# A bias row of a graph layer: added to the stored input in the first pass, or by a matmul in the last

### What is the reference?

```python
def reference(x, src, dst, ...):
    xn = _layernorm(x)
    x = x + gnn(xn, src, dst, ...)            # three graph layers, rows normalised to length 1
          + mix(xn[None], ...)[0]             # linear attention: phi_q, kv, ksum; "return out @ Wp + bp"
    x = x + ffn(_layernorm(x)[None], ...)[0]  # gate over 8 experts, the best two of them
    return x
```

### What was edited?

The first pass loads `bp` early; GpSimd adds it to the four `x` tiles of a group after they have been normalised, and SyncE stores the sums in a new DRAM tensor `xb`, from which the last pass loads. The next `x` load waits until these stores have landed, and stands behind the `xn` stores too. In the last pass the matmul `one x bp` and the preparation of `bp` go, and TensorE does the mix product ahead of the output product.

```diff
--- before.py
+++ after.py
@@ -305,6 +305,9 @@
                         sp.dma_start(g_raw[d * R:(d + 1) * R, i, m * P + d * R:m * P + (d + 1) * R],
                                      arg[f"L0_mix_{z}G{m + 1}"]).then_inc(g_in, 16)
 
+            for l in range(3):
+                sp.dma_start(k.bias[:, l, :], arg["L0_gnn_b"][l:l + 1, :].partition_broadcast(P)).then_inc(rows_in, 16)
+            sp.dma_start(k.bp[:, :], arg["L0_mix_bp"].rearrange("(o n) -> o n", o=1).partition_broadcast(P)).then_inc(rows_in, 16)
             sp.dma_start(k.drow[0:PT, 0:E].bitcast(I32), arg["dst"].rearrange("(o e) -> o e", o=1).partition_broadcast(PT)).then_inc(edges_in, 16)
             sp.dma_start(k.edge_dst[:, :].bitcast(I32), arg["dst"].rearrange("(t p) -> p t", p=PT)).then_inc(edges_in, 16)
             sp.dma_start(k.edge_src[:, :].bitcast(I32), arg["src"].rearrange("(t p) -> p t", p=PT)).then_inc(edges_in, 16)
@@ -312,19 +315,21 @@
             sp.wait_ge(filled, 1)
             sp.dma_start(k.dst_sorted[E:E + 2, :].rearrange("(a e) o -> a (e o)", a=1), no_dst[:, :]).then_inc(fills_out, 16)
             wt.load(sp, 2)
-            for l in range(3):
-                sp.dma_start(k.bias[:, l, :], arg["L0_gnn_b"][l:l + 1, :].partition_broadcast(P)).then_inc(rows_in, 16)
-            sp.dma_start(k.bp[:, :], arg["L0_mix_bp"].rearrange("(o n) -> o n", o=1).partition_broadcast(P)).then_inc(rows_in, 16)
 
             def body(g):
+                sp.wait_ge(xb_done, J * (g + 1))
+                alone(sp, w.sp_waited)
+                for i in range(2):
+                    store_pair(sp, k.xb, x, g, 2 * i, xb_out)
                 sp.wait_ge(xn_done, J * (g + 1))
                 alone(sp, w.sp_waited)
-                if not is_last(g):
-
-                    load_group(sp, x, arg["x"], g + 1, x_in)
-
                 for i in range(2):
                     store_pair(sp, k.hs[0], xn, g, 2 * i, xn_out)
+                if not is_last(g):
+                    sp.wait_ge(xb_out, 64 * (g + 1))
+                    alone(sp, w.sp_waited)
+                    load_group(sp, x, arg["x"], g + 1, x_in)
+
                 for i in range(2):
                     sp.wait_ge(p1_done, J * g + 2 * i + 2)
                     alone(sp, w.sp_waited)
@@ -337,6 +342,7 @@
             sp.wait_ge(fills_out, 16)
             sp.wait_ge(rows_in, 64)
             sp.wait_ge(xn_out, 64 * G)
+            sp.wait_ge(xb_out, 64 * G)
             for i in range(2):
                 sp.wait_ge(p_out[i], 32 * G)
                 sp.wait_ge(q_out[i], 32 * G)
@@ -353,6 +359,12 @@
                 pool.tensor_scalar(var[:, :], mv[:, :, 1], LN_EPS, None, ALU.add).then_inc(var_done, 1)
                 pool.wait_ge(var_done, g + 1)
                 pool.tensor_tensor(rstd[:, :], var[:, :], k.minus_half[0:PT, 0:J], ALU.pow).then_inc(rstd_done, 1)
+
+            def add_row(g):
+                for j in range(J):
+                    pool.wait_ge(xn_done, J * g + j + 1)
+                    alone(pool, w.pool_waited)
+                    pool.tensor_tensor(x[:, j, :], x[:, j, :], k.bp[0:PT, :], ALU.add).then_inc(xb_done, 1)
 
             def body(g):
                 for j in range(J):
@@ -375,6 +387,8 @@
 
                     need(pool, kacc_done, J * g + j)
                     pool.tensor_tensor(k.kacc[:, :], k.kacc[:, :], phk[:, j % 2, :], ALU.add).then_inc(kacc_done, 1)
+                if not is_last(g):
+                    add_row(g + 1)
 
                 pool.wait_ge(edge_ready, 4 * (g + 1))
                 alone(pool, w.pool_waited)
@@ -382,6 +396,8 @@
                 pool.indirect_dma_start(out=k.edges_sorted[:, :], out_offset=at, in_=k.edge[:, :], in_offset=None).then_inc(scattered, 16)
                 pool.indirect_dma_start(out=k.dst_sorted[:, :], out_offset=at, in_=k.edge[:, 1:2], in_offset=None).then_inc(scattered, 16)
             rstds(0)
+            pool.wait_ge(rows_in, 64)
+            add_row(0)
             groups(pool, body)
             pool.wait_ge(scattered, 32 * G)
 
@@ -1053,7 +1069,6 @@
         w1 = [w.sb(f"w1{i}", [P, C, FG], F32R) for i in "hl"]
         w2, w2_lo = w.sb("w2", [P, HC + 1, D], F32R), w.sb("w2_lo", [P, HC, D], F32R)
         b1_raw, b1 = w.sb("b1_raw", [P, FG]), w.sb("b1", [P, FG], F32R)
-        bp = w.sb("bp", [P, D], F32R)
         one_raw, one = w.sb("one_raw", [P, PT]), w.sb("one", [P, PT], F32R)
         expert = w.sb("expert", [PT, NE])
         expert_i = w.sb("expert_i", [PT, NE], I32)
@@ -1110,7 +1125,7 @@
             for i in range(2):
                 load_pair(sp, pin, k.ps[2], 0, 2 * i, p_in[i])
                 load_pair(sp, qin, k.phi_q, 0, 2 * i, q_in[i])
-                load_pair(sp, xin, arg["x"], 0, 2 * i, x_in[i])
+                load_pair(sp, xin, k.xb, 0, 2 * i, x_in[i])
             sp.wait_ge(zeroed, 4)
             sp.dma_start(w1_raw[:, :, FE:FG], arg["L0_ffn_Wg"].rearrange("(c p) e -> p c e", p=P)).then_inc(w_in, 16)
             for e in range(NE):
@@ -1126,7 +1141,7 @@
                 if ok(n) and jn % 2 == 1 and ok(n + J):
                     sp.wait_ge(xh_done, n + 1)
                     alone(sp, w.sp_waited)
-                    load_pair(sp, xin, arg["x"], group(n, jn) + 1, jn - 1, x_in[jn // 2])
+                    load_pair(sp, xin, k.xb, group(n, jn) + 1, jn - 1, x_in[jn // 2])
                 n, jn = s + 2, (j + 2) % J
                 if ok(n) and jn % 2 == 1 and ok(n + J):
                     sp.wait_ge(qn_done, n + 1)
@@ -1212,11 +1227,19 @@
                     for c in range(C):
                         mm = pe.transpose(b_tq[:, c * PT:(c + 1) * PT], qn[:, slot2(j + 1), c * P:(c + 1) * P], k.ident[0:PT, 0:PT])
                     mm.then_inc(tq_full, 1)
+                if ok(s):
+
+                    pe.wait_ge(tq_lo, s + 1)
+                    need(pe, x2_done, s)
+                    for c in range(C):
+                        part = slice(c * PT, (c + 1) * PT)
+                        mm = three(pe, b_mix[0:PT, :], qt[0][:, j % 2, part], qt[1][:, j % 2, part], m_hi[:, c, :], m_lo[:, c, :], c == 0, c == C - 1)
+                    mm.then_inc(mix_full, 1)
                 n = s - U
                 if ok(n):
 
                     if isinstance(s, int) and s == U:
-                        pe.wait_ge(w_lo, 5)
+                        pe.wait_ge(w_lo, 4)
                     pe.wait_ge(ts_lo, 2 * (n + 1))
                     need(pe, res_done, n)
                     for c in range(HC):
@@ -1224,17 +1247,6 @@
                         three(pe, b_w2[0:PT, :], st[:, part], st_lo[:, part], w2[:, c, :], w2_lo[:, c, :], c == 0, False)
                     mm = pe.matmul(b_w2[0:PT, :], st[:, HC * PT:(HC + 1) * PT], w2[:, HC, :], start=False, stop=True)
                     mm.then_inc(out_full, 1)
-                if isinstance(s, int) and s == 0:
-                    pe.wait_ge(w_lo, 1)
-                if ok(s):
-
-                    pe.wait_ge(tq_lo, s + 1)
-                    need(pe, x2_done, s)
-                    pe.matmul(b_mix[0:PT, :], one[:, :], bp[:, :], start=True, stop=False)
-                    for c in range(C):
-                        part = slice(c * PT, (c + 1) * PT)
-                        mm = three(pe, b_mix[0:PT, :], qt[0][:, j % 2, part], qt[1][:, j % 2, part], m_hi[:, c, :], m_lo[:, c, :], False, c == C - 1)
-                    mm.then_inc(mix_full, 1)
                 n = s - 1
                 if ok(n):
 
@@ -1253,7 +1265,7 @@
                         mm = pe.transpose(b_ts[:, c * PT:(c + 1) * PT], sh[:, jn, c * P:(c + 1) * P], k.ident[0:PT, 0:PT])
                     mm.then_inc(ts_full, 1)
                 if isinstance(s, int) and s == 2:
-                    pe.wait_ge(w_lo, 3)
+                    pe.wait_ge(w_lo, 2)
                 n = s - 2
                 if ok(n):
 
@@ -1269,7 +1281,6 @@
 
         @block.scalar
         def _(act):
-            act.activation(bp[:, :], k.bp[:, :], ACT.Copy).then_inc(w_hi, 1)
             act.wait_ge(eps_set, 1)
             act.wait_ge(one_set, 2)
             act.activation(one[:, :], one_raw[:, :], ACT.Copy).then_inc(w_hi, 1)
@@ -1346,19 +1357,17 @@
 
         @block.vector
         def _(dve):
-            dve.wait_ge(w_hi, 2)
-            dve.tensor_tensor(bp[S:2 * S, :], k.bp[S:2 * S, :], bp[S:2 * S, :].bitcast(F32), ALU.subtract).then_inc(w_lo, 1)
             dve.wait_ge(expert_set, 1)
             dve.tensor_copy(expert[:, :], expert_i[:, :]).then_inc(expert_done, 1)
             dve.wait_ge(expert_done, 1)
 
             def hidden_weights():
-                dve.wait_ge(w_hi, 4)
+                dve.wait_ge(w_hi, 3)
                 dve.tensor_tensor(b1[S:2 * S, :], b1_raw[S:2 * S, :], b1[S:2 * S, :].bitcast(F32), ALU.subtract).then_inc(w_lo, 1)
                 dve.tensor_tensor(w1[1][:, :, :], w1_raw[:, :, :], w1[0][:, :, :].bitcast(F32), ALU.subtract).then_inc(w_lo, 1)
 
             def output_weights():
-                dve.wait_ge(w_hi, 5)
```

(5 more changed lines are left out.)

### What did one profiled run look like?

One profiled execution on the slowest core, in us unless ns is written; L12 is line 12 of the kernel. 1 busy time (PEld: TensorE's weight loads), 2 busy tenths in 40 slices (PEclk: granted clock), 3 DMA queues, 4 the chain that ended last, 5 costly groups with the idle time before them and its releaser, 6 DMA issues. The chain is left out here.

```text
span 2767.1 us, 46813 instructions
## 1 busy us (share of the span) xinstructions
PE 2555.6 (92%) x13418; PEld 2131.2 (77%) x13418; DVE 1651.8 (60%) x3948; ACT 1067.0 (39%) x2080; POOL 1207.4 (44%) x1584
## 2 busy tenths in 40 slices
PE   5999999999999999959799976999786999999998
PEld 5888888888888888847588865888665777777776
DVE  4554545545455454436455654555556888888886
ACT  2233232332323223224344433444335555555553
POOL 2443344433434334327222273222466666665662
PEclk9999999999999999979899988999897999999999
DMA  5223221232212322156677765777555344444441
GB/s 141 60 60 96 75 67 59 59 101 69 67 59 62 101 71 63 45 136 102 201 237 239 226 133 130 240 238 237 155 93 151 112 132 129 126 124 135 123 123 53
DMA packets 147023, 334.19 MB, mean 121 GB/s; under 512 B 61815, under 2 KB 61879, under 8 KB 144191
## 3 DMA queue, kind: packets, MB, share of 16 engines
q1 hardware_dynamic: 107264, 302.24, 36.1%
q0 software_dynamic: 39680, 31.02, 6.4%
HBM read 153.69 MB, written 179.25 MB: 120 GB/s over the span
## 5 line engine op out<-in xcount | busy, mean ns | idle before, releaser
L558 DVE SCALAR_TENSOR_TENSOR a_ztl<-a_ring,a_zb,a_zth 128x500 fp32r<-128x500 f32 x160 | 116.5, 738 | 347.8 <-ACT a_zth L471 347.8
L87 PE MATMUL l_pp<-w_self_h,l_hth 128*125 128x512 f32 x640 | 267.2, 418 | 0.3 <-DVE l_htl L870 0.2
L89 PE MATMUL a_ring<-a_xth,a_w_lo 128*128 128x500 f32 x640 | 254.1, 397 | 0.0
L89 PE MATMUL l_pp<-w_self_h,l_htl 128*125 128x512 f32 x640 | 253.9, 397 | 0.0
L88 PE MATMUL l_pp<-w_self_l,l_hth 128*125 128x512 f32 x640 | 253.3, 396 | 0.0
L87 PE MATMUL a_ring<-a_xth,a_w_hi 128*128 128x500 f32 x640 | 249.3, 390 | 4.2 <-issue 4.2
L88 PE MATMUL a_ring<-a_xtl,a_w_hi 128*128 128x500 f32 x640 | 249.0, 389 | 0.0
L493 ACT ACTIVATE a_gz<-a_ring 125x256 f32<-125x256 f32 x320 | 122.2, 382 | 303.0 <-PE a_ring L89 302.8
L875 DVE TENSOR_TENSOR l_pout<-l_pp,bias 125x512 f32<-125x512 f32 x160 | 110.7, 692 | 214.1 <-PE l_pp L89 214.1
L887 ACT ACTIVATE l_h<-l_pin,l_rnorm 125x512 f32<-125x512 f32 x160 | 115.8, 723 | 263.7 <-POOL l_rnorm L850 263.7
L848 POOL TENSOR_SCALAR l_floor<-l_ss 125x1 f32<-125x1 f32 x160 | 38.4, 240 | 395.0 <-DVE l_junk L862 395.0
(11 more groups left out here) (234 smaller groups left out, 7537.2 us busy)
## 6 DMA issues: line engine op xcount, KB each, us to landing
l_pin<-kept_p SPq DMA_DIRECT2D x80, 448.0 KB
kept_h<-l_h SPq DMA_DIRECT2D x80, 448.0 KB
kept_p<-l_pout SPq DMA_DIRECT2D x80, 448.0 KB
a_x<-in_x SPq DMA_DIRECT2D x20, 896.0 KB
kept_h<-a_xn SPq DMA_DIRECT2D x40, 448.0 KB
kept_p<-a_pout SPq DMA_DIRECT2D x40, 448.0 KB
kept_phi_q<-a_phq SPq DMA_DIRECT2D x40, 448.0 KB
d_pin<-kept_p SPq DMA_DIRECT2D x40, 448.0 KB
```

Source lines behind the costliest of these rows:

```text
L87: pe.matmul(out, a_hi, b_hi, start=first, stop=False)
L89: return pe.matmul(out, a_lo, b_hi, start=False, stop=last)
L558: dve.scalar_tensor_tensor(zt[1][:, m, :], ring[m][:, 0:GT], zb[:, i, m:m + 1], zt[0][:, m, :].bitcast(F32), ALU.add, ALU.subtract).then_i ...
```

### How long did it take before?

| what | value |
|---|---|
| median of 3 runs | 2772.61 us (2770.97 to 2775.47) |
| profiled execution | 2769.31 us, span 2767.1 us |
| mean granted clock of TensorE | 0.967 |
| busy, share of span | PE 92%, DVE 60%, POOL 44%, ACT 39% |
| an add of a bias row on eviction, 125x512 (L875, DVE) | 692 ns mean |
| DMA moved | 334.19 MB, mean 121 GB/s |

### What happened to the run time?

Slower: a run takes 2.4% more time than it did.

The kernel after the change takes 2836.85 us (median of 4 runs, 2833.35 to 2841.67) beside 2771.79 us for the kernel before in the same comparison: ratio 1.0241, 95% interval 1.0229 to 1.0253, slower by 65 us. Its profiled span is 2837.2 us, beside 2767.1 us. The first instruction of the last pass (the transposes of `qn`) starts at 2126.8 us, before at 2086.9 us; from there to the end the pass takes 2837.2 - 2126.8 = 710.4 us, before 680.2 us. So 39.9 us were lost ahead of the last pass and 30.2 us in it. The last pass is the one from which a matmul was taken, and it should have got shorter.

A forecast was written before the change was run, and what follows sets the result against it. The prediction took TensorE to bound both passes: 2772.6 - 28 (last pass: bias matmul 18, `st` wait 9) + 40 (late x load, first pass) = 2784.6 us. It predicted 2784 us, range 2743 to 2832.

The forecast's parts named there:

- the load of x in the first pass: First pass: x load, issued behind eight stores and awaiting the `xb` stores, lands at 513 to 516; 40 us lost.
- The gain of 28 us: Last pass: 18 us from the removed bias matmul plus 9 us from a shorter wait for `st`, about 28 us gained.
- The split inside the sum: First pass: the 40 us loss was taken as 2.2 us a group over 18 groups.
- 512.3 - 508.71 = 3.6 us: First pass: x was needed at 508.71 but may land as late as 512.3 before TensorE stalls.
- 80 x 0.23 = 18 us: Last pass: each of 80 removed bias matmuls saves its pitch of 0.23 us, not its 0.39 us duration; 18 us gained.
- TensorE bounds both passes: First and last pass: TensorE sets the pace, its digits 9 nearly throughout, first-pass matmuls with hardly a gap.
- half of 18.5 us: Last pass: output product behind the mix matmuls lets VectorE finish `st`; half the 18.5 us wait saved, 9 us.
- the 12 us forecast: Whole kernel: net slowdown from - 28 and + 40 us on 2772.6 us, giving 2784.6 us, slower by 0.4%.

The follow-up runs named there:

- the kernel after with the stalls taken out: Kernel after the change, with VectorE's removed wait and small subtraction given back as dead work ahead of the last pass's loop: 2803.48 us, ratio 1.0132.

### Why was the prediction right in direction and wrong in size?

The prediction was 2784 us, slower by 0.4%, with a range up to 2832; measured were 2836.85 us, slower by 2.4%. Of the 70.1 us between the two profiled executions, 39.9 come from the load of x in the first pass, which the prediction had, and 30.3 from stalls of VectorE at the head of its loop in the last pass, which it had not. The gain of 28 us that was to set against the loss did not come. So the miss has two parts of about the same size, the stalls and the absent gain.

**The first pass: step and size held.** The prediction said that the load of x, put behind the stores, would land too late and cost 40 us; the last pass started 39.9 us later (35.1 to 41.8 us in the four profiled kernels with this first pass, so one execution does not fix the figure to a microsecond). With the load issued ahead of the stores again and no longer waiting for them to land, as many adds and as many bytes stored, that start moved from 2126.8 back to 2088.9 us (2086.9 before the change), and VectorE's wait for the load fell from 89.4 to 0.8 us. So the adds on GpSimd and the extra megabyte of stores per group cost about 2 us in all, and the place of the load the rest. The split inside the sum was off: taken were 2.2 us for each of 18 groups, measured were 1.6 us (the last load goes out 38.8 us late, 9.7 us of it by the second load, 29.1 / 18 = 1.6). VectorE waited about 5 us a group for the load (89.4 us, 18 times); of that 1.6 us lengthened the group and 3.4 us were covered by slack, where the prediction had 512.3 - 508.71 = 3.6 us. The 9.7 us at the start (6.8 to 7.7 us in the other three kernels with this first pass), where the second load stands behind the stores of the first group and waits for the sums to land, were not in the sum. That the two errors cancel is luck.

**The bias matmul: 80 x 0.23 = 18 us were counted as a gain, and 0 came.** This is the step that failed: the prediction started from "TensorE bounds both passes", which the first pass bears out (TensorE waited 0.2 us for other engines there before the change) and the last does not. In the last pass before the change TensorE is busy for 48.8 of 50 us (the first number behind the length; the others are PEld, DVE, ACT and POOL, then clock, DMA share, GB/s), but does not set the pace.

```profile
2286.90:2336.90 50.00, 48.82 (x276) 39.74 (x275) 42.43 (x118) 29.71 (x66) 31.69 (x50) 1.00 0.40 123
```

The kernel before, the kernel after with the stalls taken out, and the kernel before with the new order alone all take 679.9 to 680.2 us for that pass, with the matmul or without, in either order. The old order without the bias matmul took 707.8 us with 28.5 us of stalls in it, so about 679 us without them. With the new order, TensorE's wait for `y` was 42.0 us with the matmul and 60.4 us without it: the 18 us turned into waiting.

```profile
PE d_b_ty L1257 <- ACT d_y L1327: 60.4, 75, 5.4
```

What repeats is a ring through the three other engines, closed by the order of their programs: `y` (the normalised rows) and `st` (the transposed hidden rows, copied out of PSUM) on ScalarE, the low part of `st` and the statistics of the next `x` on VectorE, reciprocal roots on GpSimd, and the next `y`. In the kernel before, ScalarE's `y` starts every 7.82 us in an ordinary step (the steps with the gate's extra work are longer):

```profile
2319.59 0.80 ACT L1315 ACTIVATE d_y<-d_x,d_shift,d_rstd 125x512 f32<-125x512 f32 x1
...
2327.41 0.80 ACT L1315 ACTIVATE d_y<-d_x,d_shift,d_rstd 125x512 f32<-125x512 f32 x1
```

In the kernel after with the stalls taken out, without the bias matmul and in the new order, it is the same 7.82 us, and the timeline shows the ring closed with no slack:

```profile
2225.47 0.80 ACT L1327 ACTIVATE d_y<-d_x,d_shift,d_rstd 125x512 f32<-125x512 f32 x1
...
2228.11 0.47 ACT L1352 ACTIVATE d_st<-d_b_ts 128x375 fp32r<-128x375 f32 x1
...
2228.62 0.42 DVE L1490 TENSOR_TENSOR d_st_lo<-d_b_ts,d_st 128x250 fp32r<-128x250 f32 x1 [0.39 <-ACT d_st L1352]
...
2229.38 0.18 DVE L1496 BATCH_NORM_AGGREGATE d_mv<-d_stat 125x2 f32<-125x6 f32 x1
...
2229.76 0.23 POOL L1184 TENSOR_SCALAR d_var<-d_mv 125x1 f32<-125x1 f32 x1 [2.44 <-DVE d_mv L1496]
...
2232.05 0.57 POOL L1202 TENSOR_TENSOR d_rnorm<-d_floor,minus_half 125x1 f32<-125x1 f32 x1
...
2232.66 0.72 ACT L1321 ACTIVATE d_h<-d_pin,d_rnorm 125x512 f32<-125x512 f32 x1 [1.22 <-POOL d_rnorm L1202]
2233.29 0.80 ACT L1327 ACTIVATE d_y<-d_x,d_shift,d_rstd 125x512 f32<-125x512 f32 x1
```

From `y` ScalarE works without a pause to the end of `st` (2228.58). VectorE needs `st` for `st_lo`, and in its program the aggregation of the statistics stands behind that, though it does not need it (to 2229.56). GpSimd makes `rstd`, `shift` and then `rnorm` from there (to 2232.62), and ScalarE does `h`, for which it needs `rnorm`, ahead of the next `y`. 3.11 + 0.98 + 3.06 + 0.67 = 7.82 us. TensorE stands outside. That this ring sets the pace is read from the traces and fits the kernels that differ by the matmul or the order; no run shortened the ring itself.

**The wait for `st`: half of 18.5 us was counted as a gain, and 0 came.** The mix product was put ahead of the output product so that TensorE would wait less for `st`. That wait did fall, to 8.0 us, and the new order alone on the kernel before measured 1.0004 (0.9994 to 1.0013). The waits for `y` grew from 13.1 to 42.0 us in that kernel: the same ring.

**Not in the prediction: VectorE stalls for about 6 us at each of five jumps back to the head of its loop, 31.2 us together.** They make about half of the miss (30.3 of the 58 us between the 12 us forecast and the 70 us measured) and nearly half of the slowdown. With the bias matmul went a wait and one small subtraction on VectorE ahead of that loop, so the loop begins a little earlier in VectorE's program. With these two given back as dead work the kernel after took 1.0132 times the kernel before in place of 1.0241, and the last pass 680.1 us in place of 710.4. With the two moved from VectorE to GpSimd in the kernel before, that one grew by 1.09% (0.90 to 1.28) and had the stalls. That it is the place of the loop, and not the work of these two, shows in the kernel whose first pass issued the load of x ahead of the stores: VectorE got one wait more in that pass, nothing of the last pass was edited, and the stalls were gone there too (last pass 679.8 us). The packets of one instruction queue (q14) go with them in all eight kernels: 45 to 48 in the four without stalls, 70 to 73 in the four with them. The Trainium skill, "Runtime: NRT & Kernel Launch", section "Instruction fetch mechanics", says that an engine's program is fetched in blocks of 16 KiB, and that a taken branch whose target lies outside the two blocks held has to fetch it before it can go on. By that rule a loop can be free or not according to where it lies against the blocks. Stalls at the jump and more fetches agree with it; that they come from a block boundary, and the size of the blocks, no run here shows.

The sum as measured: 39.9 (load of x) + 30.3 (stalls: the last pass took 710.4 us with them, 680.1 without) - 0.1 (matmul and order: 680.2 us before the change, 680.1 with both changed and no stalls) = 70.1 us, the difference of the two profiled spans.

### What carries over to other kernels?

A TensorE that is busy for nearly all of a stage need not be what sets its pace: look for the instruction that repeats with a fixed period on each engine, follow what releases it round to itself, and count a removed matmul only if it lies in that ring. When a small edit changes time in a stage that it did not touch, look for "issue" waits at the first instruction of a loop and compare the packets of the instruction queues; adding or moving one or two instructions ahead of the loop told it in one run here. Before a DMA issue is put ahead of another in one queue's program, see when the later one's data is needed: here a load with a few microseconds of slack was put behind stores that the next steps did not need.

### What did the runs show of the hardware?

- A jump back to the head of VectorE's loop cost 5.8 to 6.5 us, five times, or nothing (28.5 to 31.2 us in all in the four kernels that had it), and two instructions fewer or more ahead of the loop decided which. Nothing but "issue" and some 25 more packets on one instruction queue named it.
- One stall of 6.33 us left TensorE waiting for 5.75 us (it had been busy up to then at a granted clock of 1.00). In the stretches of 50 us in which such a wait of TensorE ended the granted clock was 0.93 to 0.94 of 2.4 GHz on average, so a part of the time was at the lower level of 1.2 GHz, and from 2276.8 to 2476.8 us, with the stalls taken out, it was 1.00. As five stalls of 31.2 us lengthened the pass by 30.3 us, the lower clock added nothing that can be seen.
- GpSimd's 80 adds of 125x512 (1.30 us each) and 20.5 MB more written cost the first pass about 2 us when the load of x was issued ahead of the stores.
